# Routing tokens to experts inside the next batch's attention: a two-layer transformer kernel

## Chip, core and metric

One Trainium2 chip, one of its cores. The metric is device time of one launch in microseconds (us); lower is better. The program is one straight launch that keeps all activations on the chip.

## What is computed

Input x has 8 batches of 512 rows of 128 numbers. Four phases follow, each added to x, each on the layer norm of x:

```
x = x + attention_a(ln(x))      # 16 heads of 64, 4 key/value heads, rotary, causal
x = x + experts(ln(x))          # 8 experts, the best 2 of each row
x = x + attention_b(ln(x))      # 16 heads of 64, own keys, no mask
x = x + experts(ln(x))
# experts:
gates = softmax(x @ Wg + bg); top 2 kept, the others 0, the two divided by their sum
h = gelu(x @ W1[e] + b1[e]);  out = sum over the two e of gate[e] * (h @ W2[e] + b2[e])
```

## The kernel before, in words

Matrices are kept as pairs of float16 halves (a high one and a low one), so most products are three matmuls, and "low half" is the subtraction that makes the second. The phases run one after the other; on each engine the order of work is the program's.

**Attention** runs per batch in four steps (`STEPS`), each of four heads, and a step in 16 slots (`UNITS`), one for each head and quarter of the keys. What each engine does in a slot is written in tables, in `first_attention` (L102) and `second_attention` (L113), with one letter code per task and "|" between slots. S are scores, X the mix with the values, m the scores for row maxima of the next step, P/V projections, W the output projection of the batch before (in step 0), M, Y and TX transposes into the one PSUM bank `tr`; E exponentials, H high halves; R low halves (GpSimd, L542; in the second attention every second one waits for a cast on VectorE, L530); D normalization, C rotary, L low halves of queries and keys, LX, XL and XK the layer norm of the next batch (L496), its low half (L504) and the copy of its transpose (L509); WA and ST the residual sum (L522) and the statistics. Scores run three slots ahead of the mix. SyncE places queries, keys and row maxima by DMA at fixed places of a step (L718).

**Routing**, between attention and the experts, is a stage of its own: `route_pe` (L851), `route_act` (L882), `route_dve` (L892), `route_sp` (L1024) and `scatter_pool` (L1036), two batches per loop turn. First `dve_rstd` and `act_std` make the mean and 1/std of all rows (a Sqrt on ScalarE). Then for each batch: layer norm, high and low half, transposes, logits (12 matmuls with 8 columns), the two best experts by maxima, comparisons and products of 128x32 on VectorE (L919 to L933), counting matmuls for the place of each row in its expert's region (L867 to L875), slots (L944 to L950), and eight indirect DMAs on GpSimd that write rows to `slots_in` in memory (L1045). The softmax gates of the batch (L955 to L964) are worked out at its end. Each small VectorE operation that needs the one before waits for it by a semaphore (`link`). The rows to be sent are kept in a ring of two, `m.send`.

Behind the last batch `dve_blocks_table` (L983) makes the table of blocks of 256 rows, `pad_regions` (L1052) writes padding behind each expert's rows with eight DMAs, and `blocks_sp` (L1062) waits for pads, scatters and table, and loads the blocks, on which `blocks_pe`, `blocks_act`, `blocks_dve` and `blocks_pool` then work. `combine_dve` (L1268) adds the gated results to x.

## Time and profile before

| | us |
|---|---|
| median of three runs (2096.55 to 2104.34) | 2101.02 |
| the profiled execution, whole | 2105.1 |
| its span | 2103.4 |

| stage of the profiled execution | from, to (us) | takes |
|---|---|---|
| attention a, with set-up | 0, 748.1 | 748.1 |
| routing and first load of blocks | 748.1, 860.8 | 112.7 |
| expert blocks, combination | 860.8, 1018 | 157 |
| attention b | 1018, 1840.6 | 823 |
| routing and first load of blocks | 1840.6, 1951.7 | 111.1 |
| expert blocks, combination, output | 1951.7, 2103.4 | 151.7 |

A batch of attention takes about 84 us in a and 98.7 us in b. Over the whole span TensorE is busy for 81%, VectorE 77%, GpSimd 67%, ScalarE 63%. A view by windows gives for a stretch its length, then the busy time of each engine with its number of instructions, the granted TensorE clock (1.00 is full) and the load of the DMA engines. A matmul's duration is its latency; matmuls overlap.

### The profile page before, as it was taken

How to read it: one execution, taken by the hardware profiler on the slowest of the kernel's cores; microseconds unless marked ns; L12 is line 12 of the kernel's file. 1: busy time of each engine (PE TensorE's matmuls, PEld its weight loads, DVE VectorE, ACT ScalarE, POOL GpSimd, SP SyncE). 2: the span in 40 equal slices, each digit the busy share in tenths (PEclk: the TensorE clock that was granted, in tenths of full speed). 3: DMA queues.
4: the chain of work that ended last, by engine and by line, in shares of the span. 5: the costliest groups of instructions: out<-in, count | busy, mean ns of one | idle time of the engine just before them, and what ended most of it. 6: DMA issues, size and time to landing. Idle time of an engine off the chain costs nothing.

```text
span 2103.4 us, 57711 instructions
## 1 busy us (share of the span) xinstructions
PE 1700.5 (81%) x20832; PEld 1216.6 (58%) x20832; DVE 1625.8 (77%) x3848; ACT 1327.6 (63%) x2904; POOL 1404.1 (67%) x1436
## 2 busy tenths in 40 slices
PE   0899999999999931596399999999999999811793
PEld 0467767677677621495156666666666666610793
DVE  5787787877877657487699889797979797576686
ACT  3586776767767810495178677677778677510793
POOL 1586777767877837376088677787878787656473
PEclk9999999999999965798699999999999999955897
DMA  5212121212221112333232222232222222023235
GB/s 217 58 48 50 43 54 44 54 43 50 48 54 44 36 59 91 85 96 107 72 76 71 58 67 66 65 73 62 66 62 69 63 72 64 11 80 102 77 94 151
DMA packets 172480, 147.43 MB, mean 70 GB/s; under 512 B 23920, under 2 KB 165488, under 8 KB 171696
## 3 DMA queue, kind: packets, MB, share of 16 engines
q1 hardware_dynamic: 163120, 125.11, 23.4%
q0 software_dynamic: 9088, 18.70, 2.9%
q8 instruction: 170, 2.79, 0.6%
q14 instruction: 102, 0.84, 0.1%
HBM read 30.12 MB, written 23.15 MB: 25 GB/s over the span
## 4 chain that ended last, share of the span: by engine, by line
PE 64%; DVE 18%; POOL 5%; issue 5%; DMA 4%; ACT 3%; SPq 2%; DVEq 0%; POOLq 0%; ACTq 0%
PE mx L249 7%; PE st L284 7%; PE st L285 6%; PE pj L330 6%; DVE maxes L603 4%; PE pv L308 4%; PE pv L311 4%; PE pv L313 4%; PE pv L1136 3%; PE pj L207 3%; PE pj L209 3%; PE pj L208 3%; PE tr L321 2%; DVE xn L496 2%; POOL slots_in L1045 2%
## 5 line engine op out<-in xcount | busy, mean ns | idle before, releaser
L542 POOL TENSOR_TENSOR pl<-pf,ph 128x512 f16<-128x512 f32 (+3 forms) x1024 | 994.7, 993 | 393.8 <-ACT ph L402 287.9
L400 ACT ACTIVATE pf<-st 128x512 f32<-128x512 f32 (+3 forms) x1024 | 532.1, 520 | 187.0 <-PE st L288 106.4
L603 DVE TENSOR_REDUCE maxes<-mx 128x1 f16<-128x512 f32 (+3 forms) x1024 | 574.7, 585 | 92.8 <-PE mx L252 56.7
L308 PE MATMUL pv<-vb,ph 128*128 128x66 f16 x3328 | 408.0, 193 | 5.8 <-POOL pl L542 4.3
L311 PE MATMUL pv<-vb,ph 128*128 128x64 f16 x3328 | 407.9, 194 | 0.0
L313 PE MATMUL pv<-vb,pl 128*128 128x66 f16 x3328 | 406.2, 192 | 0.0
L402 ACT ACTIVATE ph<-st 128x512 f16<-128x512 f32 (+3 forms) x768 | 379.9, 495 | 0.0
L308 PEld LDWEIGHTS pv<-vb,ph 128*128 128x128 f16 x3328 | 312.7, 97 | 104.6 <-POOL pl L542 28.3
L249 PE MATMUL mx<-kt,turned 128*128 128x512 f16 (+3 forms) x1024 | 343.4, 343 | 27.3 <-DVE maxes L603 22.5
L284 PE MATMUL st<-turned,kt 128*128 128x512 f16 (+3 forms) x1024 | 347.6, 339 | 3.0 <-ACT ph L402 2.2
L285 PE MATMUL st<-turned,kt 65*128 65x512 f16 (+3 forms) x1024 | 349.8, 342 | 0.0
L311 PEld LDWEIGHTS pv<-vb,ph 128*128 128x128 f16 x3328 | 309.0, 97 | 61.6
L313 PEld LDWEIGHTS pv<-vb,pl 128*128 128x128 f16 x3328 | 310.4, 98 | 0.0
L1249 POOL DMA_INDIRECT returned<-ob,to x156 | 166.3, 1066 | 103.2 <-issue 52.6
L1045 POOL DMA_INDIRECT slots_in<-kt,slot x128 | 125.9, 984 | 104.2 <-DVE slot L950 65.2
L249 PEld LDWEIGHTS mx<-kt,turned 128*128 128x128 f16 x1024 | 100.1, 98 | 115.8 <-DVE maxes L603 65.1
L232 PE MATMUL tr<-ident,xn 128*128 128x128 f16 x256 | 27.1, 270 | 159.5 <-DVE xn L504 158.8
L530 DVE CAST ph<-pf 128x512 f16<-128x512 f32 x256 | 146.5, 572 | 8.4 <-ACT pf L400 6.3
L662 POOL TENSOR_TENSOR el<-rope,eh 128x512 f16<-128x512 f32 (+1 forms) x96 | 110.9, 1155 | 39.6 <-ACT eh L423 39.3
L285 PEld LDWEIGHTS st<-turned,kt 65*128 65x128 f16 x1024 | 99.6, 97 | 34.5
L554 DVE TENSOR_TENSOR y<-pv,rs 128x256 f32<-128x256 f32 x256 | 108.7, 425 | 9.0 <-DVE rs L552 0.2
L426 ACT ACTIVATE eh<-pj 128x512 f16<-128x512 f32 x128 | 76.4, 597 | 62.1 <-PE pj L209 56.0
(194 smaller groups left out, 3811.2 us busy)
## 6 DMA issues: line engine op xcount, KB each, us to landing
turned<-eh SPq DMA_DIRECT2D x256, 128.0 KB, 2.4
kt<-eh SPq DMA_DIRECT2D x320, 64.0 KB, 2.0
turned<-el SPq DMA_DIRECT2D x256, 64.0 KB, 2.1
kt<-el SPq DMA_DIRECT2D x160, 64.0 KB, 2.0
xb<-slots_in SPq DMA_DIRECT2D x78, 129.0 KB
kt<-xn SPq DMA_DIRECT2D x32, 256.0 KB
yt<-returned SPq DMA_DIRECT2D x32, 256.0 KB, 4.3
returned<-ob,to POOLq DMA_INDIRECT x156
```

The source lines that it names most:

```text
L249: last = pe.matmul(m.mx[:, k % 2, 0:keys], m.qt[par][:, h, qt * P:(qt + 1) * P], m.kt[par][:, 0, hk, 0:keys], start=True, stop=not a.causa ...
L284: pe.matmul(out, m.kt[par][:, 0, hk, keys], m.qt[par][:, h, q0:T], start=True, stop=False, skip_group_check=True)
L285: last = pe.matmul(out, m.kt[par][0:HD + 1, 1, hk, keys], m.tt[par][0:HD + 1, h, q0:T], start=False, stop=not a.causal, skip_group_check=True)
L308: pe.matmul(m.pv[:, h % 2, qt, :], m.ph[:, r, q], v[:, kc, hv, 0:VW], start=first, stop=False, skip_group_check=True)
L311: pe.matmul(m.pv[:, h % 2, qt, 0:HD], m.ph[:, r, q], v[:, kc, hv, VW:VW + HD], start=False, stop=False, skip_group_check=True)
L313: last = pe.matmul(m.pv[:, h % 2, qt, :], m.pl[:, r, q], v[:, kc, hv, 0:VW], start=False, stop=(kc == NT - 1), skip_group_check=True)
L400: last = act.activation(m.pf[:, r, q0:T], m.st[:, u % 2, q0:T], ACT.Exp, scale=HD ** -0.5)
L402: last = act.activation(m.ph[:, r, q0:T], m.st[:, u % 2, q0:T], ACT.Exp, scale=HD ** -0.5)
L542: eng.tensor_tensor(m.pl[:, r, q0:T], m.pf[:, r, q0:T], m.ph[:, r, q0:T], ALU.subtract)\
L603: dve.tensor_reduce(m.maxes[:, h // 2, qt, h % 2:h % 2 + 1], m.mx[:, k % 2, 0:(qt + 1) * P if a.causal else T], AX.X, ALU.max).then_inc(s. ...
L1045: pool.indirect_dma_start(out=s.slots_in[:, :], out_offset=bass.IndirectOffsetOnAxis(ap=m.slot[:, r, k, t:t + 1], axis=0), in_=m.send[:, r ...
L1249: pool.indirect_dma_start(out=m.returned[:, :], out_offset=bass.IndirectOffsetOnAxis(ap=m.to[:, block % HOMES, k:k + 1], axis=0), in_=m.ob ...
```

## The change

Routing of batch b is done inside the attention of batch b + 1, by new tasks in the tables. The 1/std of the batch is a power on GpSimd (`rR`) behind statistics on VectorE (`rS`), both in step 0; VectorE's home rows and layer norm (`rN`) too. In step 1 come the high half (`rH`, ScalarE), the low half (`rL`, now on GpSimd), transposes and logits (`rT`, `rG`, TensorE), their copy (`rK`) and the first pick (`rA`, `rB`); in step 2 the second pick (`rC`), choice (`rD`), places (`rP`), slots (`rE`, `rF`). The eight scatters are spread: two in step 2 (`rV`), three in step 3 (`rX`), three in step 0 of the batch after (`rY`). Only the last batch is routed behind attention, by the same functions, called in `ends`. SyncE copies the rows for the second send (`route_rows`) at the head of step 2. Logits, picks and best values are kept for all 32 row tiles, and the gates are worked out once for all (`gates_act`, `gates_dve`), behind the block table. Transposes, logits and places all go through the PSUM bank `tr`; `wait_turning_bank` makes each user of it wait for the reader of the one before. `m.send` has one buffer and shares its memory with `m.xb`, the blocks' ring. All other tasks of the tables are also put in a new order.

```diff
-    pe = ("S V0 X m00 M1 m01|S X TX|S m02 X P0|m03 m10 Y0 S X|S X Y1|P1 m11 S X m12|S m13 X P2|S X|S M0 X|"
-          "S m20 m21 X W0 W1 W2 W3|S m22 X|S P3 X m23|S m30 X|S X|S m31 P4 X m32|S X m33")
-    act = "E U0|N1 E|E K0|E|E K1 H0|E|E|E|N0 E|E|E|E|H1 E XH|E|E|E H2"
-    dve = ("m00 D Z0 XK R|R m01|m02 R C0 m03|R|D m10 R|m11 C1 R|R m12 m13|R C2|D R m20|WA m21 m22 ST LX R|"
-           "R m23 C3|R m30|D m31 R|C4 R m32 m33|R|R XL")
-    pool = "L2 R|R|R|R|R L0|R|R|R|R|R|R|R L1|R|R|R|R"
+    pe = ("S V0 X|m00 M1 S m01 X|TX S X m02 P0|Y0 m03 S m10 X|S Y1 X P1|m11 m12 S X m13|rT S X|P2 S X m20 M0|"
+          "S X|S X W0 m21|m22 W1 W2 W3 S rP X m23|S rG P3 X|m30 S X|S m31 P4 X|S X|S m32 m33 X")
+    act = "E U0 N1|E|E K0|E|rH H0 E K1|E|E|E|E N0|E|E|H1 E|E|E XH|E|E H2"
+    dve = ("m00 Z0 D R|R XK|m01 m02 R|R C0|m03 m10 D R m11|C1 R|m12 m13 rK R|C2 m20 R rC|D rD R m21|"
+           "m22 WA R rE LX ST|rF R|m23 C3 R|D m30 rS R|rA R m31 rB|R C4 m32|m33 R rN XL")
+    pool = "L2 R|R|R|R rL|L0 R rY rX|R|R rY rY|rX R|R|R|R L1|R|R|rV R rX|R rR|rV R"
     return Attention("a", True, True, 1, 5, 1, pe, act, dve, pool, ("L2",), (), ())
 
 
 def second_attention():
 
-    pe = ("m00 S X V0|M1 m01 S m02 X|S X V1|S m03 TX X m10|S X Y0|m11 P0 S X|m12 S X P1 m13|Y1 S m20 X|"
-          "S W0 W1 m21 X M0|W2 W3 S m22 X|S m23 X|S m30 X|S P2 X|m31 S X|m32 S P3 X|m33 S X")
-    act = "E U0 N1|E|E|U1 E|E H0 K0|E|E|H1 K1 E|E|N0 E|E|E|E|H2 E XH|E|H3 E"
-    dve = ("m00 D Z0 R|R|m01 m02 R m03 XK|R Z1 m10|D R|R L0|m11 m12 R|R m13 L1 m20|D R m21 WA|R m22 m23 ST|R LX|"
-           "m30 R|D L2 R|m31 R m32|R L3|m33 XL R")
-    pool = "|".join(["R"] * UNITS)
+    pe = ("S m00 V0 M1 X m01|S X m02|S X|V1 S m03 X Y0 m10|S X|rT TX S X m11|P0 S X|m12 Y1 m13 S X|"
+          "rG P1 S X rP|S X W0 m20 W1 W2|S m21 M0 W3 X|S X m22 P2|m23 S X|m30 S X m31|S m32 X|P3 S X m33")
+    act = "E U0 N1|rH E|E U1|E|K0 E|E H0|E XH|K1 E H1|E|E|N0 E|E|E H2|E|E H3|E"
+    dve = ("m00 D R Z0 rC|m01 R m02|LX R m03 rD|R Z1|D XK rK R m10|m11 R|L0 m12 R XL|m13 R|rA D L1 R|"
+           "rE rF m20 rB R|m21 R WA ST m22|R|D m23 R m30|L2 R m31|rS m32 R|L3 m33 R rN")
+    pool = "R|R rL|R|R|R rX|R|R|R rY|R|rY R|rV R|R|rY R|R|rR rV rX R|R rX"
...
+def wait_turning_bank(pe, a, s, st, task):
+    here = turned_in(a, st)
+    at = here.index(task)
+    if at:
+        x, before = st, here[at - 1]
+    else:
+        x, there = st.previous(), turned_in(a, st.previous())
+        if not there:
+            return
+        before = there[-1]
+    batch = s.routed + x.b
+    reader, count = {"M0": (s.max_kept, x.next().count(2, 1)), "M1": (s.max_kept, x.count(2, 2)),
+                     "Y0": (s.y_kept, x.previous().count(2, 1)), "Y1": (s.y_kept, x.previous().count(2, 2)),
+                     "TX": (s.x_kept, x.b + 2), "rT": (s.r.kept, batch), "rG": (s.r.logit_kept, batch),
+                     "rP": (s.r.taken, batch)}[before]
+    wait(pe, reader, count)
...
+        for task in ROUTE_STEP:
+            route_dve(dve, m, s, B - 1, task)
...
+    def ends(last):
+        for i in range(NT * TOP - sum(slot.count("rY") for slot in a.pool), NT * TOP):
+            route_send(pool, m, s, g, B - 2, i)
+        route_scale(pool, m, s, B - 1)
+        route_low(pool, m, s, B - 1)
+        for i in range(NT * TOP):
+            route_send(pool, m, s, g, B - 1, i)
...
+def route_turn(pe, m, s, b):
+    wait(pe, s.r.low, s.routed + b + 1)
+    for part in range(2):
         for t in range(NT):
+            last = pe.transpose(m.tr16[:, (part * NT + t) * P:(part * NT + t + 1) * P],
+                                m.send[:, t, 0, part * D:(part + 1) * D], m.ident16[:, :])
+    last.then_inc(s.r.turned, 1)
...
+def route_high(act, m, s, b):
+    wait(act, s.r.normed, s.routed + b + 1)
+    wait(act, s.r.turned, s.routed + b)
+    wait(act, s.r.scattered, sent_upto(s, b))
+    act.activation(m.send[:, :, 0, 0:D], m.xr[:, :, :], ACT.Copy).then_inc(s.r.high, 1)
+def route_scale(pool, m, s, b):
+    wait(pool, s.r.linked, linked_before(s, b, "rN"))
+    tiles = slice(b * NT, (b + 1) * NT)
+    pool.tensor_tensor(m.rstd[:, tiles], m.var[:, tiles], m.power[:, :], ALU.pow).then_inc(s.r.scaled, 1)
+def route_low(pool, m, s, b):
+    wait(pool, s.r.high, s.routed + b + 1)
+    pool.tensor_tensor(m.send[:, :, 0, D:2 * D], m.xr[:, :, :], m.send[:, :, 0, 0:D], ALU.subtract)\
+        .then_inc(s.r.low, 1)
+def route_rows(sp, m, s, b):
+    wait(sp, s.r.low, s.routed + b + 1)
+    sp.dma_start(m.send[:, :, 1, 0:2 * D], m.send[:, :, 0, 0:2 * D]).then_inc(s.r.row_kept, 16)
+def route_send(pool, m, s, g, b, i):
+    t, k = divmod(i, TOP)
+    if i == 0:
+        wait(pool, s.r.homes, s.routed + b + 1)
+        wait(pool, s.r.slots, s.routed + b + 1)
+        wait(pool, s.r.row_kept, 16 * (s.routed + b + 1))
+        pool.sem_inc(g.carried, 1)
+    pool.indirect_dma_start(out=s.slots_in[:, :],
+                            out_offset=bass.IndirectOffsetOnAxis(ap=m.slot[:, k, t:t + 1], axis=0),
+                            in_=m.send[:, t, k, :], in_offset=None).then_inc(s.r.scattered, 16)
+ROUTE_STEP = {"rS": 0, "rN": 0, "rK": 1, "rA": 1, "rB": 1, "rC": 2, "rD": 2, "rE": 2, "rF": 2}
+LINKED = {"rS": 7, "rN": 0, "rK": 0, "rA": 1, "rB": 5, "rC": 5, "rD": 0, "rE": 1, "rF": 4}
+def linked_before(s, b, task):
+    turns = s.routed // B + 1
+    return turns + (s.routed + b) * sum(LINKED.values()) + sum(list(LINKED.values())[:list(LINKED).index(task)])
+def route_dve(dve, m, s, b, task):
+    r = s.r
+    nth = s.routed + b + 1
     all_ = [P, NT, EXPERTS]
+    tiles = slice(b * NT, (b + 1) * NT)
+    logit, one1, one2 = (x[:, tiles, :] for x in (m.logit, m.one1, m.one2))
+    best = [m.best[:, k, tiles] for k in range(TOP)]
     rank = m.rank[:, :].unsqueeze(1).to_broadcast(all_)
     over = lambda v: v.unsqueeze(2).to_broadcast(all_)
+    before = linked_before(s, b, task)
+    done = [0]
+    def link(ins):
+        done[0] += 1
+        ins.then_inc(r.linked, 1)
+    def linked():
+        dve.wait_ge(r.linked, before + done[0])
+    if task == "rS":
+        wait(dve, s.stats, b + 1)
+        bn = m.bn[:, b * NT * BN:(b + 1) * NT * BN].rearrange("p (n v) -> p v n", v=BN)
+        mean_e, sum_e, mean_o, sum_o = (bn[:, v, :] for v in (1, 2, 4, 5))
+        half, var, mean = (x[:, tiles] for x in (m.half, m.var, m.mean))
+        link(dve.tensor_tensor(half, mean_e, mean_o, ALU.subtract))
+        link(dve.tensor_tensor(var, sum_e, sum_o, ALU.add))
+        link(dve.tensor_tensor(mean, mean_e, mean_o, ALU.add))
+        linked()
+        link(dve.scalar_tensor_tensor(out=half, in0=half, scalar=0.25, in1=half, op0=ALU.mult, op1=ALU.mult))
+        link(dve.tensor_scalar(mean, mean, 0.5, None, ALU.mult))
+        linked()
+        link(dve.scalar_tensor_tensor(out=var, in0=var, scalar=1 / D, in1=half, op0=ALU.mult, op1=ALU.add))
+        linked()
+        link(dve.tensor_scalar(var, var, EPS, None, ALU.add))
+    elif task == "rN":
+        wait(dve, r.scaled, nth)
+        wait(dve, r.low, nth - 1)
+        wait(dve, r.scattered, sent_upto(s, b))
+        dve.tensor_scalar(m.send[:, :, :, 2 * D:ROW].bitcast(F32).rearrange("p t k c -> p k (t c)"),
+                          m.first_home[:, :, :], float(b * T), None, ALU.add).then_inc(r.homes, 1)
+        for t in range(NT):
+            n = b * NT + t
+            last = dve.tensor_scalar(m.xr[:, t, :], m.x[:, n * D:(n + 1) * D], m.mean[:, n:n + 1], m.rstd[:, n:n + 1],
+                                     ALU.subtract, ALU.mult)
+        last.then_inc(r.normed, 1)
+    elif task == "rK":
+        wait(dve, r.turned, nth)
+        wait(dve, r.logits, nth - 1)
+        dve.tensor_copy(m.xrt[:, :, :], m.tr16[:, :].rearrange("p (x q) -> p x q", x=2)).then_inc(r.kept, 1)
+    elif task == "rA":
+        wait(dve, r.logits, nth)
+        dve.scalar_tensor_tensor(out=logit, in0=m.tr32[:, 0:NT * EXPERTS].rearrange("p (t e) -> p t e", e=EXPERTS),
                                  scalar=1 / WSCALE, in1=m.bg[:, :].unsqueeze(1).to_broadcast(all_),
+                                 op0=ALU.mult, op1=ALU.add).then_inc(r.logit_kept, 1)
+        wait(dve, r.logit_kept, nth)
+        link(dve.tensor_reduce(best[0], logit, AX.X, ALU.max))
+    elif task in ("rB", "rC"):
+        linked()
+        k = 0 if task == "rB" else 1
+        src, one = ((logit, one1), (m.t3[:, :, :], one2))[k]
+        if k:
+            link(dve.tensor_reduce(best[1], src, AX.X, ALU.max))
+            linked()
+        link(dve.tensor_tensor(m.t1[:, :, :], src, over(best[k]), ALU.is_equal))
+        linked()
+        link(dve.tensor_tensor(m.t1[:, :, :], m.t1[:, :, :], rank, ALU.mult))
+        linked()
+        link(dve.tensor_reduce(m.t2[:, :], m.t1[:, :, :], AX.X, ALU.max))
+        linked()
+        link(dve.tensor_tensor(one, rank, over(m.t2[:, :]), ALU.is_equal))
+        if not k:
+            linked()
+            link(dve.scalar_tensor_tensor(out=m.t3[:, :, :], in0=one, scalar=-3e38, in1=logit,
+                                          op0=ALU.mult, op1=ALU.add))
+    elif task == "rD":
+        linked()
+        wait(dve, r.placed, nth - 1)
+        dve.tensor_tensor(m.choice[:, :, :], one1, one2, ALU.add).then_inc(r.chosen, 1)
+    elif task == "rE":
+        wait(dve, r.placed, nth)
+        wait(dve, r.taken, nth - 1)
         link(dve.tensor_tensor(m.t3[:, :, :], m.free[:, :].unsqueeze(1).to_broadcast(all_),
+                               m.tr32[:, 0:NT * EXPERTS].rearrange("p (n e) -> p n e", e=EXPERTS), ALU.add))
+        linked()
+        dve.tensor_tensor(m.free[:, :], m.free[:, :], m.tr32[:, NT * EXPERTS:(NT + 1) * EXPERTS], ALU.add)\
+           .then_inc(r.taken, 1)
+    elif task == "rF":
+        linked()
+        wait(dve, r.scattered, sent_upto(s, b))
+        for k, one in enumerate((one1, one2)):
+            link(dve.tensor_tensor(m.t1[:, :, :], m.t3[:, :, :], one, ALU.mult))
+            linked()
             link(dve.tensor_reduce(m.slot_f[:, k, :], m.t1[:, :, :], AX.X, ALU.add))
+            linked()
+        dve.tensor_copy(m.slot[:, :, :], m.slot_f[:, :, :]).then_inc(r.slots, 1)
+    assert done[0] == LINKED[task]
...
+def gates_act(act, m, s):
+    wait(act, s.gate_logit, 1)
+    act.activation(m.logit[:, :, :], m.logit[:, :, :], ACT.Exp).then_inc(s.r.exped, 1)
+GATES, TABLE = 10, 13
+def gates_dve(dve, m, s):
...
+    gate, total = m.logit[:, :, :], m.gate_sum[:, :]
+    dve.tensor_tensor(gate, gate, over(m.best[:, 0, :]), ALU.subtract).then_inc(s.gate_logit, 1)
+    wait(dve, s.r.exped, s.turn + 1)
+    link(dve.tensor_reduce(total, gate, AX.X, ALU.add))
+    link(dve.reciprocal(total, total))
+    link(dve.tensor_tensor(gate, gate, over(total), ALU.mult))
+    for k, one in enumerate((m.one1, m.one2)):
+        link(dve.tensor_tensor(one[:, :, :], gate, one[:, :, :], ALU.mult))
+        link(dve.tensor_reduce(m.gate[:, k, :], one[:, :, :], AX.X, ALU.add))
+    link(dve.tensor_tensor(total, m.gate[:, 0, :], m.gate[:, 1, :], ALU.add))
+    link(dve.tensor_scalar(total, total, GATE_FLOOR, None, ALU.max))
+    link(dve.reciprocal(total, total))
+    assert done[0] == GATES
+    dve.tensor_tensor(m.gate[:, :, :], m.gate[:, :, :], total.unsqueeze(1).to_broadcast([P, TOP, TILES]), ALU.mult)\
+       .then_inc(s.counted, 1)
...
+        m.xr = rope[:, 1, :].rearrange("p (n d) -> p n d", d=D)
+        m.xrt = rope[:, 4, :].bitcast(F16).rearrange("p (x q) -> p x q", x=2)
+        m.send = sb("send", [P, NT, TOP, ROW], F16)
+        m.xb = m.send[:, :, :, :]
```

## Rows read from the trace of the kernel before

**Rows 1.** The page, part 2: busy tenths and granted clock in 40 slices of 52.6 us.
```profile
PE   0899999999999931596399999999999999811793
PEclk9999999999999965798699999999999999955897
```

**Rows 2.** By windows: both holes; output projection to first slots; region ends to first block.
```profile
748.10:860.78 112.68, 15.15 (x225) 11.73 (x226) 74.55 (x350) 8.48 (x18) 63.45 (x64) 0.51 0.31 87
1840.60:1951.67 111.07, 15.21 (x226) 11.77 (x227) 74.28 (x350) 8.48 (x18) 62.47 (x64) 0.51 0.32 88
...
748.10:762.24 14.14, 1.89 (x28) 1.46 (x28) 10.53 (x48) 3.09 (x5) 0.00 (x0) 0.59 0.12 38
841.88:860.78 18.90, 0.01 (x1) 0.04 (x2) 4.06 (x16) 0.00 (x0) 7.16 (x8) 0.50 0.49 99
```

**Rows 3.** GpSimd's timeline: start, duration, instruction (xcount), idle time before it.
```profile
536.83 1.16 POOL L662 TENSOR_TENSOR el<-rope,eh 128x512 f16<-128x512 f32 x1
...
765.95 0.95 POOL L1045 DMA_INDIRECT slots_in<-kt,slot  x1 [0.30 <-issue]
...
1288.57 2.31 POOL L542 TENSOR_TENSOR pl<-pf,ph 128x512 f16<-128x512 f32 x2 [0.36 <-DVE ph L530]
```

**Rows 4.** By windows: steps 1, 2, 3 of a batch of attention a, then step 0.
```profile
523.08:543.23 20.15, 18.18 (x244) 12.68 (x244) 18.51 (x37) 15.78 (x42) 15.76 (x20) 1.00 0.21 51
543.23:562.87 19.64, 18.73 (x252) 13.40 (x252) 17.09 (x38) 15.37 (x40) 15.95 (x20) 1.00 0.22 52
562.87:581.39 18.52, 17.96 (x244) 12.83 (x244) 15.35 (x35) 15.27 (x40) 15.62 (x20) 1.00 0.23 56
581.39:607.10 25.71, 25.33 (x311) 20.10 (x311) 16.95 (x41) 15.70 (x41) 15.99 (x20) 1.00 0.17 41
```

**Rows 5.** By windows: steps 1, 2, 3 of a batch of attention b, then step 0.
```profile
1273.54:1297.62 24.08, 22.58 (x282) 13.96 (x281) 22.69 (x41) 18.74 (x36) 18.56 (x17) 1.00 0.27 66
1297.62:1320.31 22.69, 22.69 (x290) 14.44 (x289) 21.20 (x42) 18.22 (x36) 19.14 (x17) 1.00 0.28 68
1320.31:1342.37 22.06, 22.06 (x282) 14.07 (x281) 19.67 (x38) 18.15 (x35) 18.51 (x17) 1.00 0.32 78
1342.37:1372.24 29.87, 29.51 (x346) 21.32 (x345) 21.03 (x43) 18.25 (x36) 18.42 (x17) 1.00 0.21 50
```

**Rows 6.** VectorE's timeline: layer norm and its low half, in attention and in a hole.
```profile
534.68 3.39 DVE L496 TENSOR_SCALAR xn<-x,mean,rstd 128x128 f32<-128x128 f32 x4
...
751.79 1.12 DVE L496 TENSOR_SCALAR xn<-x,mean,rstd 128x128 f32<-128x128 f32 x4
753.60 0.69 DVE L504 TENSOR_TENSOR xn<-xn 128x512 f16<-128x512 f32 x1 [0.69 <-ACT xn L441]
...
1288.41 2.80 DVE L496 TENSOR_SCALAR xn<-x,mean,rstd 128x128 f32<-128x128 f32 x4
...
1295.94 1.57 DVE L504 TENSOR_TENSOR xn<-xn 128x512 f16<-128x512 f32 x1
```

**Rows 7.** By windows: the picks of one batch in a hole.
```profile
757.10:760.00 2.90, 0.37 (x8) 0.29 (x8) 2.53 (x14) 0.23 (x1) 0.00 (x0) 0.50 0.13 40
```

**Rows 8.** The chain that ended last: landing of a scatter, and of the last pad.
```profile
772.26 2.28 DMA slots_in<-kt,slot
...
851.63 6.08 DMA slots_in<-nothing
```

**Rows 9.** Groups of instructions by form, 748 to 862: busy us, mean ns of one.
```profile
L1008 DVE TENSOR_TENSOR kt<-block_no,count 128x273 f32<-128x273 f32 x1 | 0.4, 445 | 0.0
```

**Rows 10.** By windows: a longer batch of attention a, and two stretches in it.
```profile
336.65:424.57 87.92, 81.52 (x1046) 59.68 (x1046) 67.60 (x147) 61.92 (x163) 63.01 (x76) 0.98 0.20 47
406.00:412.00 6.00, 4.12 (x65) 2.95 (x63) 4.08 (x9) 3.75 (x10) 6.00 (x8) 1.00 0.22 50
412.00:418.00 6.00, 6.00 (x60) 4.12 (x59) 3.42 (x9) 3.16 (x7) 2.09 (x3) 0.72 0.35 84
```

**Rows 11.** Waits of 336.65 to 424.57: total us, times, longest us.
```profile
PE mx L249 <- DMA turned<-el: 3.1, 3, 1.6
```

306 lines of the change are left out of this document (117 added, 189 removed).

## Prediction

> **What bounds the kernel now.** I read the page's forty slices first, then the span cut at the stage borders, then single steps, then the timelines of VectorE, GpSimd and the chain. In the slices [rows 1] TensorE is nearly full except in two holes, where the granted clock falls too. The holes are the two routing stages. From the end of attention's last output projection to the moment when the first block of rows for the experts is in memory they take 112.68 and 111.07 us [rows 2], with TensorE busy for 15 us and at the low one of its two clock levels. They are a chain on one batch at a time: VectorE picks the experts, then eight indirect DMAs on GpSimd, each 0.95 us with 0.30 us ahead of it, so 1.26 [rows 3].
>
> In attention the reader should compare the four steps of a batch (a step is four heads, sixteen slots): steps 1, 2, 3 and the next batch's step 0. In stage a they take 20.15, 19.64, 18.52 and 25.71 us [rows 4], in stage b 24.08, 22.69, 22.06 and 29.87 us [rows 5]. TensorE is busy for nearly all of each; step 0 holds the output projection. VectorE is busy for 81% of a batch in a and 86% in b, GpSimd for 75% and 76%. So TensorE bounds attention, but the other two aren't far, and the change gives both more work.
>
> **What goes.** Both holes, up to what the last batch still needs. The first batch of routing took 14.14 us from the end of the output projection to its slots [rows 2]. For the last batch in the changed kernel I correct this: less 1.0 us (Sqrt on ScalarE, reciprocal and two copies, 750.76 to 751.79), less 0.6 us (the normalization of the next batch between choice and places lasted 1.1 us, the places take 0.5), less 0.1 us (the gate's subtraction, moved), plus 0.5 us for the low half on GpSimd (1.16 us for the same subtraction of 128x512 [rows 3] against 0.69 us on VectorE [rows 6]), plus 0.4 us for two more small VectorE operations, plus a power on GpSimd. No row shows that power; its bounds are 0.2 us (small VectorE operations, 14 in 2.90 us [rows 7]) and 1.16 us (a full low half), and I take 0.5, nearer to the small one, since it has four columns. Sum 14.14 - 1.0 - 0.6 - 0.1 + 0.5 + 0.4 + 0.5 = 13.8 us.
>
> Behind the slots stands what stood there before: from the cast of the region ends to the first block's load 18.90 us [rows 2, 8], namely eight pads, each issued by SyncE after a register load, a landing of 6.08 us, and the load. Beside it lie the last batch's eight scatters: 0.9 us to start, 8 x 1.26 and 2.3 us to land are 13.3 us, against 15.8 us up to the last pad's landing (841.88 to 851.63 + 6.08); they are hidden with 2.5 us to spare. GpSimd's three left-over sends of the batch before, 3.8 us, lie beside the output projection's 7 us. The table of blocks (4.5 us) is moved ahead of the gates, and the gates of all rows at once are about eleven operations of up to 128x256 with one exponential. At 0.45 us for 128x273 [rows 9] seven large ones are 3.2 us, four small ones at 0.2 to 0.35 and the exponential 2 us, together 5.3 us, done some 10 us after the slots: hidden under the 18.90, with 9 us of cover. Without the cover they would cost those 5.3 us twice.
>
> So a hole shrinks to 13.8 + 18.9 = 32.7 us. Gain: (112.7 - 32.7) + (111.1 - 32.7) = 158.4 us.
>
> **What is added in attention**, for seven of the eight batches of each stage:
> - TensorE: eight transposes and twenty tiny matmuls. In the holes TensorE was busy 15.15 us for eight batches at the low clock, 1.9 us a batch [rows 2]; at the high one about 1.0 us.
> - VectorE alone: statistics (7 operations) 1.2, home rows and normalization 1.3, transposed copy 0.6, then 20 small ones, at 0.21 us each [rows 7], so 4.2 us. Together 7.3 us.
> - VectorE's waits for GpSimd. This is the term that decides. The four normalizations took 1.12 us in the hole; in attention the same four took 3.39 us in a and 2.80 us in b, and the low half of 128x512 took 1.57 us instead of 0.69 [rows 6]. GpSimd's low halves run in a row beside them (1288.57 beside 1288.41) [rows 3], and the extra is one or two of those. Reductions and everything that reads PSUM kept their times. Of the added operations 23 a batch are of the kinds that were stretched (two inputs in SBUF, or scalar operations and casts from SBUF): statistics 7, home and normalization 5, first pick 4, second 3, choice 1, slots 3. Extra per operation: (2.80 - 1.12) / 4 = 0.42 us in b, 0.57 in a, 0.88 for the single one. Bounds: nothing (as in the holes, where GpSimd only issued DMAs), and a whole GpSimd operation each, 23 x 0.97 = 22 us. I take 0.42, as for the many small ones GpSimd will run dry in between (in b every second low half waits for a cast that stands behind these very operations on VectorE): 23 x 0.42 = 9.7 us. VectorE's added time is 7.3 + 9.7 = 17 us a batch.
> - How much of that reaches the end. Steps 1 and 2 of a batch already hold such extras and step 3 holds none. In b VectorE is busy 3.02 and 1.53 us more than in step 3, and these steps are 2.02 and 0.63 us longer [rows 5]; of that 0.63 is TensorE's own added work, so 2.0 of 4.55, or 44%. In a it is 3.16 and 1.74 us more for 1.63 and 1.12 longer, 0.77 of it TensorE's own: 2.0 of 4.9, or 40% [rows 4]. With 45%, 17 us cost 7.6 us. TensorE's 1.0 us lies partly in those stalls; 0.4 is counted. Sum 8.0 us a batch.
> - ScalarE: one copy of 0.63 us a batch where it is idle for over 20 us of 84: nothing. If it came late, the low half and the turning would only slip within a step.
> - GpSimd: eight scatters at 1.26, one low half 1.16, a power 0.5: 11.7 us a batch on top of 63.3 of 84.0 us (a) [rows 4] and 74.6 of 98.7 (b) [rows 5]. Spread over three steps it is at most 3.8 us in one; the step of b with three sends would have 18.51 + 3.8 = 22.3 us of GpSimd work in 22.06 us, so it is just full. I count it as hidden by the lead of three slots between a low half and its mix; uncovered it is the third rival.
> - SyncE: one copy of the rows a batch, issued at the head of a step and ahead of the placing of queries and row maxima; it waits for the low half made a step earlier, so nothing. Were that late, all placing would queue behind it.
> - The reordered tables: first query's low half on GpSimd two slots earlier and the maxima that need it one slot later, the bank for transposed things now shared by eight users with a wait before each. I count both as nothing; no row shows them.
> - New waits. GpSimd's power waits for the statistics on VectorE, and low halves and sends are queued behind it; the normalization waits for the power, with casts and maxima behind it; VectorE's copy and first pick wait for TensorE's transposes and logits, and the next transposed maxima wait for that pick, and in step 2 for the slots' first sum, with scores and mixes behind them. Each stands one to three slots (1.2 to 1.5 us each) behind its source, so on time they cost nothing; late by a slot, one such wait is 1.2 to 1.5 us a batch, 17 to 21 us in all, which the range takes in.
>
> 14 batches x 8.0 = 112 us. **The sum** against the profiled execution (2105.1 us, of which the span is 2103.4): 2105.1 - 158.4 + 112 = 2058.7. The three timed runs have the median 2101.0, 4.1 us less, so I say 2055 us.
>
> The Trainium skill, "SBUF — State Buffer", section "SBUF: two separate sides", says that VectorE (two SBUF inputs or a two-port mode) and GpSimd take an exclusive lock for a whole instruction and that the loser blocks fully. The trace agrees in kind (1.57 against 0.69 us). By that rule taken at its worst each of the 23 operations waits for a full low half, and the added VectorE time would be 29 us rather than 17, that is 12 us x 0.45 = 5.4 us more a batch and 2055 + 14 x 5.4 = 2131 us in all; I don't take it, because the four normalizations met two or three such waits, not four.
>
> **Rivals.**
> 1. *The waits don't come* (the picks mostly meet GpSimd while it sends). VectorE adds 7.3 us, x 0.45 is 3.3, with TensorE's 0.6: 3.9 us a batch, 55 us in all: 2101.0 - 158.4 + 55 = 1998 us. For it: ten of GpSimd's added us are sends, and in the hole VectorE kept its times beside them. Against: no send stands in step 1, where three tasks do. Chance 0.18.
> 2. *VectorE becomes the bound and the share is not 45% but all.* Two idle times stay: what step 0 has more than step 3, since it waits there for the output projection ahead of the new tasks (a: 8.8 - 3.2 = 5.6, b: 8.8 - 2.4 = 6.4), and step 3's own, since no task is put there (3.2 and 2.4) [rows 4, 5]. a: 67.9 + 17 + 5.6 + 3.2 = 93.7 against 84.0; b: 84.6 + 17 + 6.4 + 2.4 = 110.4 against 98.7. 7 x (9.7 + 11.7) = 150: 2101 - 158.4 + 150 = 2093 us. For it: only two buffers of maxima lie between TensorE and VectorE. Against: in steps 1 and 2 of today more than half of the extra was absorbed. Chance 0.20.
> 3. *GpSimd comes late, TensorE pauses, and its clock falls* (slower than before). The place is the way from GpSimd's low half of a query through a DMA to the next maxima in a. The batch from 336.65 did the same work as its neighbours in 87.92 instead of 84.0 us; TensorE waited for that DMA, GpSimd was busy 6.00 of 6.00 us, and in the next 6 us the granted clock was 0.72 [rows 10, 11]. That is 3.9 us for one such stumble. Once in each batch, on top of the forecast: 11.9 x 14 = 167, 2110 us; on top of rival 2 it is 2147. I say 2128. It decides from 11.3 us added a batch on, where the gain of 158.4 is used up. Chance 0.18.
> The forecast itself has 0.44.
>
> **Range and chances.** The range reaches from rival 1 nearly to rival 3: 1995 to 2130 us. About 0.5% (10.5 us) is what a measurement of this kernel can tell from no change. Faster by more: the forecast, rival 1 and four tenths of rival 2, 0.70. Within: most of the rest of rival 2, 0.12. Slower: rival 3 and the bad edge of rival 2, 0.18.
>
> **What would show it.** Holes of 31 to 35 us with the gates done before the first block's rows arrive. Home rows and normalization in attention at 2.5 to 3.5 us rather than 1.3, statistics at about 3 rather than 1.2. Batches of 92 us in a and 107 in b (rival 1: 88 and 103; rival 2: 95 and 108; rival 3: above 96 and 111 with granted clock below 1). The prediction is wrong if the holes stay above 45 us (then scatters or gates lie on the path), or if batches grow though VectorE is idle as before (then it is a wait for the shared bank, for a DMA or for a send).

## The result, and the profile after

The changed kernel takes 2082.29 us (median of 5 runs, 2078.43 to 2086.81) against 2102.84 (5 runs) before: a ratio of 0.9911, with a 95% interval of 0.9891 to 0.9932. The forecast said 2055, so the sign is right and the gain is 20.5 us where 46 were expected. The profiled execution took 2081.04 us, of which the span is 2079.0.

The page of the changed kernel, parts 2 and 4, its slices answering to [rows 1]; then the first line of part 4 before the change:
```profile
PE   0898889888988887497399999999999999983893
PEclk9999999999999998799599999999999999997897
...
PE 41%; DVE 35%; POOL 9%; issue 6%; DMA 3%; ACT 3%; SPq 2%; DVEq 0%; POOLq 0%; ACTq 0%
DVE maxes L661 10%; PE pj L378 6%; POOL pl L600 5%; DVE ph L588 4%; PE mx L274 4%; PE st L332 3%; PE st L333 3%; PE pv L1245 3%; PE pj L232 2%; PE pv L356 2%; PE pv L359 2%; PE pv L361 2%; DVE y L612 2%; DVE xn L554 2%; POOL slots_in L967 2
```
```profile
PE 64%; DVE 18%; POOL 5%; issue 5%; DMA 4%; ACT 3%; SPq 2%; DVEq 0%; POOLq 0%; ACTq 0%
```
The holes have shrunk, and in attention a TensorE has lost its unbroken row of nines. In the chain that ended last VectorE has gone from 18% to 35% (its row maxima from 4% to 10%), and GpSimd from 5% to 9%.

By windows (stretch, its length, then busy us and count of PE, PEld, DVE, ACT, POOL, the granted clock, DMA share and GB/s): both holes, and the first hole's part up to the slots. They answer to [rows 2]:
```profile
821.79:854.16 32.37, 1.83 (x28) 1.49 (x29) 16.07 (x66) 1.04 (x2) 9.93 (x10) 0.54 0.28 67
1895.03:1927.05 32.02, 1.83 (x28) 1.50 (x29) 16.05 (x65) 1.04 (x2) 9.93 (x10) 0.57 0.32 67
821.79:835.96 14.17, 1.83 (x28) 1.47 (x28) 7.98 (x40) 0.63 (x1) 2.20 (x2) 0.58 0.07 20
```
32.37 and 32.02 us where 112.68 and 111.07 stood: 159.4 us gained, 158.4 forecast. Slots in 14.17 us (forecast 13.8).

By windows, steps 1, 2, 3 and 0 of one batch of attention a, then of attention b, which answer to [rows 4] and [rows 5]:
```profile
563.87:586.63 22.76, 20.71 (x264) 14.69 (x264) 21.95 (x51) 17.04 (x42) 16.16 (x20) 0.90 0.23 57
586.63:608.53 21.90, 19.00 (x260) 13.45 (x260) 20.66 (x50) 15.63 (x40) 16.13 (x20) 1.00 0.21 51
608.53:629.03 20.50, 18.20 (x244) 12.78 (x244) 15.56 (x35) 15.53 (x41) 18.79 (x23) 1.00 0.25 63
629.03:657.87 28.84, 25.67 (x308) 20.19 (x308) 20.09 (x46) 15.55 (x40) 21.43 (x26) 0.98 0.17 43
...
1275.70:1302.85 27.15, 23.67 (x306) 14.67 (x303) 26.73 (x58) 18.99 (x38) 19.96 (x18) 1.00 0.23 54
1302.85:1328.86 26.01, 23.26 (x302) 14.55 (x299) 24.99 (x53) 18.18 (x36) 19.53 (x19) 1.00 0.32 81
1328.86:1352.33 23.47, 22.61 (x286) 13.75 (x283) 22.42 (x39) 18.09 (x35) 20.55 (x19) 1.00 0.31 76
1352.33:1383.25 30.92, 29.64 (x350) 21.36 (x347) 24.35 (x50) 18.23 (x35) 23.51 (x22) 1.00 0.25 63
```
A batch of a takes 94.0 us in place of 84.0, one of b 107.55 in place of 98.70. Attention a, from its start to the first hole, grew by 73.7 us, and b, from its layer norm to its last output, by 61.1, together 134.8 where 112 were forecast. The expert stages kept their length within 0.3 us. So the books close: 2105.1 - 159.4 + 134.8 = 2080.5, beside 2081.04 measured. The miss lies in attention alone. VectorE's time grew by 10.4 us a batch in a (67.9 to 78.26) and 13.9 in b, not by 17, yet the batches grew by 10.0 and 8.85.

Who waits for it, in one batch of b (waits: total us, times, longest), and two of the routing's groups there (busy us, mean ns):
```profile
PEld mx L274 <- DVE maxes L661: 9.5, 9, 1.5
PE mx L274 <- DVE maxes L661: 6.1, 8, 1.1
...
L1026 DVE TENSOR_SCALAR rope<-x,mean,rstd 128x128 f32<-128x128 f32 x4 | 2.0, 564 | 0.0
L1007 DVE TENSOR_TENSOR half<-bn 128x4 f32<-128x4 f32 x1 | 1.1, 1145 | 0.0
```
The same two waits are 2.6 and 0.9 us in the kernel with tables alone (below). With the home rows, 0.2, the normalization is 2.2 us in b and 2.3 in a, a little under my 2.5 to 3.5; the statistics chain, from 556.72 to 559.9, is 3.2 us in a.

### The profile page after: what moved, and what is told of

It reads as the page before. It is cut to its first block, busy times and chain, and to the rows that moved or that the text cites. A ratio compares the mean times of both kernels' runs of the same rounds, so it can differ in the third digit from the quotient of the medians.

```text
span 2079.0 us, 57278 instructions
## 1 busy us (share of the span) xinstructions
PE 1720.0 (83%) x20832; PEld 1218.7 (59%) x20832; DVE 1688.5 (81%) x3744; ACT 1324.2 (64%) x2884; POOL 1424.1 (68%) x1469
## 4 chain that ended last, share of the span: by engine, by line
PE 41%; DVE 35%; POOL 9%; issue 6%; DMA 3%; ACT 3%; SPq 2%; DVEq 0%; POOLq 0%; ACTq 0%
DVE maxes L661 10%; PE pj L378 6%; POOL pl L600 5%; DVE ph L588 4%; PE mx L274 4%; PE st L332 3%; PE st L333 3%; PE pv L1245 3%; PE pj L232 2%; PE pv L356 2%; PE pv L359 2%; PE pv L361 2%; DVE y L612 2%; DVE xn L554 2%; POOL slots_in L967 2%
## 5 line engine op out<-in xcount | busy, mean ns | idle before, releaser
L600 POOL TENSOR_TENSOR pl<-pf,ph 128x512 f16<-128x512 f32 (+3 forms) x1024 | 984.4, 980 | 358.8 <-ACT ph L460 203.9
L458 ACT ACTIVATE pf<-st 128x512 f32<-128x512 f32 (+3 forms) x1024 | 526.5, 516 | 247.9 <-PE st L336 153.4
L356 PE MATMUL pv<-vb,ph 128*128 128x66 f16 x3328 | 412.7, 194 | 18.1 <-POOL pl L600 16.7
L356 PEld LDWEIGHTS pv<-vb,ph 128*128 128x128 f16 x3328 | 313.6, 97 | 126.4 <-POOL pl L600 52.6
L1358 POOL DMA_INDIRECT returned<-ob,to x156 | 160.7, 1030 | 105.4 <-issue 57.7
L588 DVE CAST ph<-pf 128x512 f16<-128x512 f32 x256 | 178.1, 696 | 15.4 <-ACT pf L458 14.5
L967 POOL DMA_INDIRECT slots_in<-send,slot x128 | 127.4, 995 | 52.3 <-issue 30.7
L332 PEld LDWEIGHTS st<-turned,kt 128*128 128x128 f16 x1024 | 99.5, 97 | 57.3 <-issue 12.0
L490 ACT ACTIVATE rows<-tr 2x512 f16<-2x512 f32 x128 | 74.0, 578 | 71.1 <-PE tr L286 70.4
```

The costliest lines, as they stand in the source:

```text
L332: pe.matmul(out, m.kt[par][:, 0, hk, keys], m.qt[par][:, h, q0:T], start=True, stop=False, skip_group_check=True)
L356: pe.matmul(m.pv[:, h % 2, qt, :], m.ph[:, r, q], v[:, kc, hv, 0:VW], start=first, stop=False, skip_group_check=True)
L458: last = act.activation(m.pf[:, r, q0:T], m.st[:, u % 2, q0:T], ACT.Exp, scale=HD ** -0.5)
L588: dve.tensor_copy(m.ph[:, r, q0:T], m.pf[:, r, q0:T]).then_inc(s.cast, 1)
L600: eng.tensor_tensor(m.pl[:, r, q0:T], m.pf[:, r, q0:T], m.ph[:, r, q0:T], ALU.subtract)\
L967: pool.indirect_dma_start(out=s.slots_in[:, :], out_offset=bass.IndirectOffsetOnAxis(ap=m.slot[:, k, t:t + 1], axis=0), in_=m.send[:, t, k ...
```

## Experiments

Nine of the sixteen kernels are one base, the new tables with nothing of the routing inside attention, and eight additions to it (the routing follows behind, batch by batch, so their whole times say nothing and are left out). The others are the changed kernel, or the kernel before, with an edit; their ratios are to the kernel before. A period of b is from one mark (second half of the row maxima kept) to the same mark of the next batch. In a the batches of one kernel differ (81.9 to 88.3 us with tables alone), so there I give the span from the first mark of a half of the maxima to the last. Two kernels with the same attention code, the first below and the kernel before with new tables, have 643.2 and 640.7 us in a, and 755.5 and 755.6 in b: differences under some 2.5 us in a tell nothing.

### The tables alone, and scatters alone

```diff
-            elif task[0] == "r" and main and st.b and st.g == ROUTE_STEP[task]:
-                route_dve(dve, m, s, st.b - 1, task)
...
+        for b in range(B):
+            for task in ROUTE_STEP:
+                route_dve(dve, m, s, b, task)
```

> The changed kernel with its new order tables, but nothing of the routing stands inside attention: all eight batches are routed one after another behind the last one, so the result is the same and the whole is longer (eight times about 30 us a phase in place of one). What is read is the period of one batch in the middle of attention: before 84.0 us in a and 98.7 us in b, changed kernel 94.0 and 107.55. Theory (the added VectorE work makes the batches longer): 83.5 to 84.8 us in a and 98.2 to 99.5 us in b. Rival (the reordered tables and the bank that is now turned into in another order cost time by themselves): at least 86.5 us in a or 101 us in b.

The second kernel adds, where the changed kernel scatters:

```diff
+        pool.indirect_dma_start(out=m.elsewhere[:, :], out_offset=..., in_=m.nothing[:, 0, :], in_offset=None)
```

> The kernel with the new tables and without routing in attention, plus eight scatters of the same size in each batch, in the slots in which the changed kernel issues them, of rows that nobody reads. Theory (VectorE's work is what costs): at most 1.5 us a batch in a and 0.5 us in b above the kernel with tables alone, because GpSimd has 16 us of spare time in a and 21 us in b in a batch. Rival (the scatters stand ahead of L2's low half, which makes the row maxima and so TensorE late, or their DMA traffic holds up the score transfers): 3 us or more a batch in a, and about nothing in b, which has no low half L2.

By windows, steps 0 to 3 of a batch of b, with tables alone:
```profile
1503.10:1532.37 29.27, 29.27 (x350) 21.41 (x347) 21.00 (x44) 18.22 (x35) 18.34 (x17) 1.00 0.23 56
1532.37:1555.39 23.02, 22.46 (x286) 13.72 (x283) 22.49 (x44) 18.45 (x36) 18.51 (x17) 1.00 0.29 70
1555.39:1578.13 22.74, 22.57 (x294) 14.38 (x291) 20.58 (x40) 18.09 (x35) 18.20 (x17) 1.00 0.28 67
1578.13:1600.43 22.30, 22.11 (x286) 13.93 (x283) 20.03 (x39) 18.09 (x36) 18.23 (x17) 1.00 0.32 78
```
97.33 us, 1.4 less than before, and in a 643.2 us in place of 651.9. The theory had 98.2 to 99.5 and the rival over 101: both fell, and the tables are a gain of some 17 us over the 14 batches, which I had counted as nothing. Note step 1: VectorE is busy 22.49 of 23.02 us before any routing.

Groups by form in the same batch of b (busy us, mean ns | idle before), with tables alone and then with scatters:
```profile
L602 DVE CAST ph<-pf 128x512 f16<-128x512 f32 x32 | 18.7, 583 | 3.5 <-ACT pf L471 3.5
```
```profile
L609 DVE CAST ph<-pf 128x512 f16<-128x512 f32 x32 | 25.1, 783 | 2.4 <-ACT pf L478 2.3
L395 POOL DMA_INDIRECT elsewhere<-nothing,fixed_slot x8 | 8.1, 1010 | 1.2 <-issue 1.2
```
The period is 99.53 us, so eight scatters cost 2.2 us a batch in b, and in a 3.3 (23.1 over 7, the span being 666.4 us). The theory (at most 0.5 in b) fell; the rival had the size for a, but not that b pays too. VectorE's casts went from 583 to 783 ns, 6.4 us a batch, though GpSimd had over 20 us to spare. Does the scatter hold the cast? The timeline of the same kernel:
```profile
1559.61 0.99 POOL L395 DMA_INDIRECT elsewhere<-nothing,fixed_slot  x1 [0.15 <-issue]
...
1603.31 0.99 POOL L395 DMA_INDIRECT elsewhere<-nothing,fixed_slot  x1 [0.15 <-issue]
1604.32 2.27 POOL L621 TENSOR_TENSOR pl<-pf,ph 128x512 f16<-128x512 f32 x2
...
1559.65 0.43 DVE L609 CAST ph<-pf 128x512 f16<-128x512 f32 x1
1605.18 1.71 DVE L609 CAST ph<-pf 128x512 f16<-128x512 f32 x1
```
No: the cast that starts within a scatter takes 0.43 us, as an unhindered one does. The one at 1605.18 meets the two low halves that run in a row after a scatter, and takes 1.71. But scatters don't make such pairs; with tables alone a batch of b has as many (26), for example
```profile
1590.32 2.27 POOL L614 TENSOR_TENSOR pl<-pf,ph 128x512 f16<-128x512 f32 x2 [0.36 <-DVE ph L602]
```
and its longest cast is 1.11 us. What the scatters change is when the low halves run against the casts: three of the 32 casts now take 1.35, 1.71 and 1.74 us, and others are a little longer. How the 6.4 us of casts become 2.2 us of a batch isn't isolated.

In a VectorE has no such casts, and yet a pays more. Six batches of a by windows, and TensorE's waits in them, with tables alone and then with scatters:
```profile
156.73:656.15 499.42, 479.36 (x6265) 357.54 (x6265) 405.00 (x883) 373.52 (x966) 377.44 (x457) 0.99 0.21 50
PE mx L274 <- DVE maxes L675: 11.9, 6, 2.0
```
```profile
156.02:677.90 521.88, 485.01 (x6265) 357.53 (x6265) 405.52 (x883) 374.87 (x967) 420.38 (x501) 0.99 0.22 53
PE mx L274 <- DVE maxes L682: 11.8, 6, 2.0
PE pv L357 <- POOL pl L621: 9.6, 17, 1.1
PE st L333 <- DMA turned<-rows: 8.7, 10, 1.5
```
VectorE is as busy as before and TensorE waits for its maxima as before. New are waits of the mix for GpSimd's low halves, 9.6 us, and of the scores for the DMA that places the row maxima, 8.7 us: 3.0 us a batch of the 3.7 by which these batches are longer. In a the scatters cost through GpSimd itself, though it is busy for only 420 of 522 us.

### The same GpSimd time without a DMA

```diff
-        pool.indirect_dma_start(...)
+        pool.tensor_tensor(m.xr[:, 0:3, :], m.xr[:, 0:3, :], m.xr[:, 0:3, :], ALU.subtract)
```

> The kernel with the new tables and without routing in attention, plus in each place of a scatter one GpSimd operation on 128x384 elements (about 0.9 us) that nobody reads and no DMA. Theory (a scatter costs because GpSimd, while it makes the descriptors, holds VectorE's casts: 583 ns a cast without, 783 ns with the eight scatters, and period b 97.3 to 99.5 us): casts at 680 ns or more and a period in b of 98.7 to 99.8 us. Rival (the scatters' DMA traffic or their descriptors alone do it): casts near 583 ns and 97.3 to 98.0 us in b. Rival (what counts is that GpSimd's own low halves come later): casts near 583 ns but the period at 99 us or more.

```profile
L607 DVE CAST ph<-pf 128x512 f16<-128x512 f32 x32 | 22.2, 693 | 2.9 <-ACT pf L476 2.6
L395 POOL TENSOR_TENSOR rope<-rope 128x384 f32<-128x384 f32 x8 | 7.6, 955 | 0.0
```
Casts at 693 ns, as the theory had it, and periods of 98.3 to 98.8 us, in part below its 98.7: about half of the scatters' cost in b comes back without a transfer, and in a all of it (666.2 us against 666.4). But the stand-in does what a scatter does not; a cast that starts while it runs (from 1560.48, for 0.82 us) waits for it:
```profile
1560.71 0.87 DVE L607 CAST ph<-pf 128x512 f16<-128x512 f32 x1
```
So in b this run can't tell how much is GpSimd's time and how much that hold. In a VectorE is only 0.5 us a batch busier for it (407.8 us over six batches for 405.0), and the cost comes back without any transfer: there GpSimd's time makes it. My wording, that making descriptors holds the casts, was wrong by the timeline above.

### VectorE's instructions alone, in two kinds

```diff
+        link(dve.tensor_tensor(q[k][:, w], q[k][:, w], q[3][:, w], ALU.max))
+        link(dve.tensor_reduce(m.scratch_max[:, k:k + 1], q[k][:, w], AX.X, ALU.max))
```

> The kernel with the new tables and without routing in attention, plus instructions on VectorE alone: as many as the routing has, of the same sizes, chained in the same way and in the same slots, on data that nobody reads; no routing on TensorE, ScalarE, GpSimd or the queues. Theory (VectorE's own time passes to the end nearly whole in a and by two thirds in b): 7 to 10 us a batch above tables alone in a, 6 to 9 us in b. Rival (the loss is made by what the other engines do for the routing, or by waits between engines): under 4 us in both.

> As the kernel with VectorE's instructions alone, but each of them is a reduction over the same number of elements with one input and a result of one column in place of an operation with two inputs or a copy. If the added cost comes from VectorE and GpSimd holding each other up at the memory (single-source reductions being free of that), the batches are 2 us or more shorter than in that kernel, and the instruction of the routing are under 0.3 us each; if it is VectorE's plain time, both kernels have the same periods within 1 us.

The added group of 128x32 in one batch of b, two inputs, then one input:
```profile
L398 DVE TENSOR_TENSOR rope<-rope 128x32 f32<-128x32 f32 x11 | 6.6, 604 | 0.3
```
```profile
L398 DVE TENSOR_REDUCE scratch_max<-rope 128x1 f32<-128x32 f32 x11 | 2.0, 184 | 0.3
```
Six batches of a, with two inputs:
```profile
155.89:708.99 553.10, 495.80 (x6265) 363.83 (x6265) 471.77 (x1081) 376.73 (x966) 379.23 (x457) 0.97 0.19 45
PE mx L274 <- DVE maxes L735: 42.1, 24, 2.4
```
The theory holds for the first kernel in b (7.9 of 6 to 9 us) and in a (8.9 of 7 to 10: the span is 705.5 us, 62.3 over tables alone). For the second the first of the two readings holds, that the two engines hold each other up: the operations are under 0.3 us each, and the batch 5.7 us shorter. 604 ns against 184 is the 0.42 us of the forecast, but in this group only: over all 23 operations VectorE's time differs by 5.8 us a batch in b (92.99 and 87.18), 0.25 each, not by 9.7. The periods in b are 105.20 and 99.48: the instructions with two inputs cost 7.9 us a batch in b, and 62.3 us in all in a; the same number with one input 2.2 and 19.9. So the waits are three quarters of VectorE's price in b and two thirds in a, and in b they pass nearly whole (5.7 of 5.8).

> The kernel with the new tables and without routing in attention, with both additions of the runs before: the instructions on VectorE alone and the eight scatters a batch, on data that nobody reads. Theory (the routing's cost is these two, and each is a cost by itself): in b 97.3 us for the tables, 7.9 for VectorE and 2.2 for the scatters, so 106.5 to 108 us, against 107.6 in the changed kernel; the span from the first to the last turned maxima of a 643 + 44 + 23 = 706 to 714 us, against 721.5. Rival (the two hide each other, as both only fill VectorE's spare time): under 105.8 us in b. Rival (what the other engines do for the routing, on TensorE, ScalarE and SyncE, carries the rest): well under 106.5 us in b, so that over 1.5 us is left to them.

Period of b 106.9 us, as the theory had it, and a 721.1. The 44 us in that text for a was a misreading of mine: the span with VectorE's instructions is 62.3 us over tables alone, so the sum of the two costs is 85.4 and not 67. Together they are 77.8 in a, 7.6 less than their sum, and 9.6 a batch in b where 10.1 would be the sum: they hide each other a little, in a by 9%. The changed kernel has 107.6 and 721.5, 0.7 us a batch more in b and nothing clear in a. What it does for the routing on TensorE, ScalarE, SyncE and in the low half on GpSimd costs no more than that, and VectorE, too, is 1.0 us a batch busier there in b than with the dummies.

### The form of the instruction

```diff
-        link(dve.tensor_tensor(m.t1[:, :, :], m.t1[:, :, :], rank, ALU.mult))
+        link(dve.scalar_tensor_tensor(out=m.t1[:, :, :], in0=m.t1[:, :, :], scalar=1.0, in1=rank,
+                                      op0=ALU.mult, op1=ALU.mult))
```

> The changed kernel, with the routing's VectorE operations that have both inputs in SBUF (two-tensor operations and the tensor-with-scalar operations of the statistics, the home rows and the normalization) written as scalar-tensor-tensor operations with a factor of 1.0 or an equal second input; the same values, the same count. Theory (these two forms wait for GpSimd's running instruction, and the scalar-tensor-tensor form does not, as the rows show: 604 ns against about 180 for 128x32): the routing's VectorE time falls by 5 to 8 us a batch, the period in b to 101 to 104 us and the whole to 2005 to 2045 us. Rival (the long instructions of this kind are an effect of the place in the queue or of the operands, and the form does not matter): the same within 0.5%, 2072 to 2092 us.

> As the kernel with the routing in scalar-tensor-tensor form, and attention's own normalization of the next batch (four operations of 128x128 and the low half of 128x512) in that form too. Theory (the same wait stands there: 647 to 1003 ns for 128x128, 0.7 to 1.6 us for 128x512): another 10 to 25 us less than that kernel. Rival: nothing within 5 us, since these stand where VectorE has spare time.

> As the kernel before it in this list, and also VectorE's casts of the exponentials (256 of them, 0.41 us when nothing holds them, 0.70 us in the mean in the changed kernel) as scalar-tensor-tensor operations, which should take 0.68 us whatever GpSimd does. Theory: the mean of a cast does not fall, but the scatters no longer hold VectorE up: within 10 us of the kernel before it, and the scatters then cost nothing. Rival (the casts become 0.68 us where they had 0.5): 10 to 25 us more.

Groups by form over the whole execution, the changed kernel and then with the other form:
```profile
L1049 DVE TENSOR_TENSOR t<-t,rank 128x32 f32<-128x32 f32 x32 | 14.1, 440 | 1.1
```
```profile
L1050 DVE SCALAR_TENSOR_TENSOR t<-t,rank 128x32 f32<-128x32 f32 x32 | 14.1, 440 | 1.1
```
The same 14.1 us: a scalar-tensor-tensor operation with two inputs in SBUF waits as the two-tensor one does. Times: 2079.66 and 2081.86 us (ratios 0.9899 [0.9881, 0.9918] and 0.9904 [0.9885, 0.9923]), no change beside the 0.9911 of the changed kernel; with the casts too 2140.58 (1.019 [1.0172, 1.0208]), since a cast then takes 994 ns in the mean in place of 696: it waits as before and is longer by itself (684 ns for 128x512 in this form where nothing waits, 410 for a cast). My theory, that the form decides, fell in all three; in the first two the rival holds, in the third it was worse than the rival's 10 to 25 us.

The Trainium skill, "SBUF — State Buffer", section "SBUF: two separate sides", counts a VectorE operation with two SBUF inputs among those that need the exclusive lock. The trace agrees (604 ns with two inputs against 184 with one); it also shows a loser waiting for two GpSimd instructions in a row, as the 1.71 us above. The worst case that I had worked out from that page, 29 us of VectorE and 2131 us, did not come: the waits were 5.8 us a batch.

### The kernel before, with the new tables

```diff
-    pe = ("S V0 X m00 M1 m01|S X TX|S m02 X P0|m03 m10 Y0 S X|...
+    pe = ("S V0 X|m00 M1 S m01 X|TX S X m02 P0|Y0 m03 S m10 X|...
```

> The kernel before, whole, with its own routing behind attention and its holes, but with the new order tables of attention (the routing's names struck out of them) and the waits at the turning bank that follow the tables. Theory (the tables alone take 1.1 us a batch off a and 1.4 us off b, as the periods without routing show: 643 against 652 us and 755.5 against 763.6 us from the first turned maxima to the last): 2080 to 2092 us, about as fast as the whole change, so that the moved routing itself returns next to nothing. Rival (the gain of the tables belongs to the other things of that kernel, as gates and serial routing): 2097 to 2106 us, as before, and the moved routing then brings all of the 20 us.

2085.41 us, ratio 0.9920 [0.9904, 0.9937], and a period of 97.4 in b. As the theory had it, this is the gain of the whole change (2082.29, 0.9911) within the intervals. Moving the routing took 159 us out of the holes and put 80.8 (a) and 69.1 (b) into attention (721.5 - 640.7 and 824.7 - 755.6), and some more at the edges, for a net of 3 us, which the intervals don't tell from nothing.

### Where in a batch the time stands

Three chains of the routing's size on data that nobody reads, all in one step of the batch (here 1; the other two kernels have 0 and 3):

```diff
-            elif task[0] == "r" and main and st.b and st.g == ROUTE_STEP[task]:
+            elif task in ("rB", "rC", "rF") and main and st.b and st.g == 1:
```

> The kernel with the new tables and without routing in attention, plus three chains of VectorE instructions (the size of the first pick, the second pick and the slot numbers: 14 instructions, 5 to 8 us) that nobody reads, all in step 1 of a batch. In b this step has VectorE busy in 22.5 of 23.0 us before the addition. Theory (a step is as long as its fullest engine wants, plus half a microsecond; the share that passes is a matter of what VectorE has to spare in that step): step 1 longer by what VectorE is busier, within 0.7 us, and the other steps within 0.2 us of the kernel with tables alone. Rival (a fixed share passes, as the 45% of the forecast): 2.5 to 4 us of some 7.

> The same three chains, all in step 0 of a batch, where VectorE is busy in 21.0 of 29.3 us in b and TensorE in all of it. Theory (spare time): VectorE busier by 5 to 8 us, step 0 longer by 0.5 to 2.5 us only. Rival (an instruction passes whole wherever it stands, since it delays the next maxima by itself): 5 us or more.

> The same three chains, all in step 3 of a batch, where VectorE is busy in 20.0 of 22.3 us in b. Theory (spare time): the step is longer by VectorE's addition less about 2 us. Rival (a fixed share): under 4 us of some 7.

By windows of b, the step that holds the chains, one fence for each kernel (step 1, step 0, step 3):
```profile
1573.56:1600.66 27.10, 23.17 (x286) 13.66 (x283) 26.38 (x59) 18.57 (x36) 18.51 (x17) 1.00 0.25 60
```
```profile
1534.70:1564.87 30.17, 29.46 (x350) 21.34 (x347) 25.82 (x59) 18.32 (x36) 18.35 (x17) 1.00 0.23 54
```
```profile
1614.50:1640.23 25.73, 22.67 (x286) 13.87 (x283) 24.65 (x54) 18.21 (x35) 18.22 (x17) 1.00 0.28 68
```
Against the table-only kernel VectorE has 3.89, 4.82 and 4.62 us more, and the steps are 4.08, 0.90 and 3.43 longer: shares of 1.05, 0.19 and 0.74; no other step moved by over 0.1. VectorE had less added than the 5 to 8 us expected, and step 3 took 0.8 us more than the theory said; but in b no share is fixed: the same 15 instructions (14 in the expectation) pass whole into a step where VectorE has half a microsecond to spare, and only by a fifth into one where it has eight. In a the three gave 667.5, 667.6 and 665.2 us, 22 to 24 us over tables alone wherever they stood: there the theory fell. For step 0 the timeline of VectorE shows a reason (idle time before an instruction and what ended it in brackets); for steps 1 and 3 it stays open:
```profile
169.76 0.89 DVE L735 TENSOR_REDUCE maxes<-mx 128x1 f16<-128x256 f32 x2 [0.63 <-PE mx L277]
175.39 0.69 DVE L654 TENSOR_TENSOR x<-pj,x 128x512 f32<-128x512 f32 x1 [4.74 <-PE pj L379]
...
180.21 0.28 PE L274 MATMUL mx<-kt,turned 128*128 128x256 f16 x1 [1.78 <-DVE maxes L735]
```
VectorE sits idle for 4.74 us until the output projection is there, and two of the chains are queued behind that, so they use none of it; then TensorE waits 1.78 us for the maxima. There spare time counts only in the slots where the new work stands.

### Edits that follow

```diff
-ROUTE_STEP = {..., "rE": 2, "rF": 2}
+ROUTE_STEP = {..., "rE": 2, "rF": 3}
-    sends, order = {"rV": 2, "rX": 3, "rY": 0}, ...
+    sends, order = {"rV": 3, "rX": 0, "rY": 0}, ...
```

> The changed kernel, with the slot numbers (five VectorE operations, 2.6 to 3.3 us) moved from step 2 to step 3 of the next batch, where VectorE has no routing, and the scatters behind them: two in step 3 and six in step 0 of the batch after. Theory (VectorE's time passes to the end by what each step has to spare; in b step 3 has 22.4 of 23.5 us busy and step 2 25.0 of 26.0, with step 3 stretched by only 1.4 us against 3.3 in step 2): 0 to 1.5 us a batch less, 2060 to 2085 us. Rival (the time passes whole wherever it stands): 2078 to 2090 us, step 2 shorter and step 3 longer by the same. Rival (the scatters in step 0, which already is the longest, hold up its transfers and the normalization's wait): 2090 to 2120 us.

2064.06 us, 0.9815 [0.9797, 0.9833], within the first theory's 2060 to 2085. Steps 2 and 3 of b:
```profile
1508.59:1532.66 24.07, 23.09 (x302) 14.51 (x299) 22.38 (x48) 18.19 (x36) 18.21 (x17) 1.00 0.32 79
1532.66:1556.51 23.85, 22.27 (x286) 13.96 (x283) 22.18 (x44) 18.09 (x35) 19.52 (x19) 1.00 0.30 73
```
Step 2 lost 1.96 us (26.03 before the edit in the same batch), step 3 gained 0.63 (from 23.22). Not all of this is spare time used: step 2 lost its two scatters as well and step 3 one, and step 0 took these three and stayed at 31.16 (31.19 before the edit). Which of the two gave how much is open.

```diff
-        link(dve.tensor_tensor(half, mean_e, mean_o, ALU.subtract))
...
+        for n in range(b * NT, (b + 1) * NT):
+            link(dve.bn_aggr(m.moments[:, n, :], m.bn[:, n * BN:(n + 1) * BN]))
```

> The changed kernel, with the seven small VectorE operations of the statistics chain (35 us in all, 2.2 us a batch, three of them held by GpSimd) replaced by four single-input aggregations (one a tile) and the addition of the small constant. Theory (VectorE's routing time passes to the end by 0.7 to 0.9, and single-input operations are not held): 0.8 to 1.2 us of VectorE a batch saved or more, 8 to 20 us of the whole, 2062 to 2075 us. Rival (step 0's time is set by something else, such as the score chain): 2078 to 2086 us.

2074.60 us, 0.9876 [0.9860, 0.9893]. Step 0 of b is 30.37 us for 31.19, with VectorE's time 0.74 less: passed whole, and the time lies at the slow end of the theory's 2062 to 2075.

> The changed kernel with both of the edits that made it faster: the slot numbers moved to step 3 with the scatters behind them, and the statistics by single-input aggregations. Theory (each gives its own, 18 and 8 us, as they stand in different steps): 2052 to 2062 us, faster than the kernel before by 2.0 to 2.5%. Rival (step 0, into which six scatters were moved, takes back what the aggregation saves there): 2062 to 2070 us.

2054.56 us (5 runs, 2053.19 to 2067.43), 0.9793 [0.9764, 0.9822]: the two add up (18 and 8 us below 2082), and this is faster than both kernels. Its period in b is 105.4.

## Why the forecast was right or wrong

- **The holes** were right: 32.4 and 32.0 us for 32.7, slots in 14.17 for 13.8, with the gates hidden: they ran from 840.21 to 845.29, and the first block's load came at 854.16. Only the power was mis-sized, 1.04 us for the 0.5 taken. The cover of the pads held.
- **GpSimd "I count it as hidden by the lead of three slots between a low half and its mix"** is the step that failed. The scatters alone cost 23.1 us in a and 14.0 in b, 37 us in all. In a just that lead was too short: TensorE's mixes wait for low halves (9.6 us in six batches, none before) and its scores for the row maxima's DMA (8.7 us), though GpSimd has a fifth of its time to spare. In b the casts on VectorE are 200 ns longer in the mean; how that becomes 2.2 us a batch is argued, not isolated.
- **"The reordered tables: I count both as nothing"** failed the other way: -8.6 us in a (-11.1 in the kernel before with new tables) and -8.2 in b.
- **VectorE's term** came out near in total, 116 us (62.3 + 53.8) for 7.6 x 14 = 106, but by luck: two errors nearly cancel. The added time was oversized: 17 us a batch, where the dummy instructions added 8.9 in b and 11.1 in a (in b own time 3.1 net of shorter casts, waits 5.8 for 9.7, since an operation waited 0.25 us in the mean and not 0.42). And the share "with 45%" was undersized: 0.89 in b for these and 0.80 in a, and by step of b from 0.19 to 1.05. I took it from how steps 1, 2 and 3 differ in the kernel before, and there took off TensorE's own extra in step 2 but not in step 1 (0.52 us in b, 0.22 in a; with it the share would have been lower still). Step 1 had 1.4 us of VectorE left in the kernel before and 0.5 with the new tables, so what I put there had to pass.
- **TensorE and the rest**, 0.4 us a batch, SyncE and ScalarE nothing: near, 0.7 in b and nothing clear in a. But the places on TensorE wait for VectorE's choice 1.5 us in each batch of a (9.0 us in six), one of the new waits that were to be on time. The kernel with dummies alone, which has no such wait, is as long in a.
- The sum of these in place of mine: -16.8 + 37.1 + 116.1 is 136.4; -7.6 in a and -3.8 in b for the two costs meeting, and 5.5 for the rest make 130.5, beside 130.7 between the marks. With the 4 us outside the marks it is the 134.8.
- **Rivals.** In b the batch (107.55) lies between the forecast and rival 2's 110.4; in a it is rival 2's number (93.7 forecast there, 94.0 measured), but not its mechanism alone: VectorE's instructions pass with 0.80 in a, and the scatters' 3.3 us a batch come on top through GpSimd. "The share is all" is right for step 1 of b. Rival 1 is refuted (the waits came). Rival 3's mechanism shows in a small form: in step 1 of the batch of a shown above, TensorE is busy 20.71 of 22.76 us and the granted clock is 0.90. Over six batches of a it is 0.99 with tables alone and with scatters, and 0.97 with VectorE's dummy instructions and in the changed kernel. What that costs no run isolates, and it did not turn the sign. "Batches of 92 and 107" was off by 2.0 in a and right within 0.6 in b.

## What to carry to other kernels

Price work moved under a full engine slot by slot: what an engine has to spare counts only where the new instructions stand in its queue, and where it is busy 98% of a step everything passes. Work on an engine with spare time can still cost, here 3.3 us a batch on a GpSimd that is 81% busy: look at what stands behind it in the queue, and who waits for that. When a change comes with a reordering, run the reordering on the old kernel first; here it gave as much as the whole change.

## Not expected of the hardware

- A scatter's 1.0 us on GpSimd does not hold VectorE (0.43 us for a cast started inside one, where a GpSimd subtraction makes it 0.87), yet eight of them a batch made the casts of b 200 ns longer in the mean, as GpSimd's low halves then ran at other times against them.
- Small two-input operations on VectorE (128x32) took 604 ns in the mean beside GpSimd's low halves and 184 with one input; writing one of them in the scalar-tensor-tensor form changed nothing (440 and 440 ns over the whole execution).
- A power of 128x4 on GpSimd takes 1.04 us, as much as a scatter.
